# Another order of GpSimd's and ScalarE's small jobs in the first batch of an MLP, and a woven last pair of blocks

**Trace summary.** How to read it: one execution, slowest core, us unless ns; L and a number is a source line. 1 busy time by engine, 2 the same in 40 slices (tenths; PEclk the granted TensorE clock), 3 DMA queues, 4 the chain that set the end, 5 groups by cost and what they waited for, 6 DMA issues and landing times.

```text
span 924.6 us, 13394 instructions
## 1 busy us (share of the span) xinstructions
PE 898.8 (97%) x4617; PEld 520.2 (56%) x4617; DVE 699.3 (76%) x1201; ACT 404.8 (44%) x1044; POOL 421.2 (46%) x432
## 2 busy tenths in 40 slices
PE   8999999999999999999999999988999999999998
PEld 6888534444445888833444444433456666666664
DVE  5988888887766898878888886675768857766445
ACT  2473475555553166266565565435313221221211
POOL 0581115464431680111656763285857754552113
PEclk9999999999999999999999999999999999999999
DMA  9945323456867515401444576703041221211001
GB/s 331 343 133 175 99 62 91 81 87 129 194 167 187 206 57 192 116 12 35 79 82 95 104 179 169 241 26 83 23 109 47 40 41 46 40 37 51 1 1 46
DMA packets 159048, 97.98 MB, mean 106 GB/s; under 512 B 129922, under 2 KB 130562, under 8 KB 157956
## 3 DMA queue, kind: packets, MB, share of 16 engines
q1 hardware_dynamic: 158404, 96.50, 39.8%
q10 hardware_dynamic: 576, 0.62, 0.2%
HBM read 61.18 MB, written 4.19 MB: 71 GB/s over the span
## 4 chain that ended last, share of the span: by engine, by line
PE 72%; issue 8%; DVE 8%; POOL 7%; ACT 2%; DMA 2%; SPq 0%; DVEq 0%; POOLq 0%
PE pair L1405 14%; PE acc L1427 14%; PE pair L1504 13%; PE kvp L1339 10%; PE kvp L1449 6%; PE pair L1361 5%; PE acc L1449 4%; PE kvp L1441 2%; DVE qk_bias L1245 2%; POOL x L568 2%; PE acc L1351 1%; ACT ls L743 1%; POOL qk_bias L639 1%; DVE mx L855 1%; PE kvp L1382 1%
## 5 line engine op out<-in xcount | busy, mean ns | idle before, releaser
L1504 PE MATMUL pair<-mreg,qk_bias 128*128 128x512 f16 x768 | 181.9, 381 | 12.1 <-DVE qk_bias L1245 11.6
L1405 PE MATMUL pair<-mreg,hT 128*128 128x512 f16 x768 | 171.6, 379 | 2.7 <-DMA hT<-xs 2.7
L1405 PEld LDWEIGHTS pair<-mreg,hT 128*128 128x128 f16 x768 | 74.6, 98 | 96.6 <-issue 4.4
L1504 PEld LDWEIGHTS pair<-mreg,qk_bias 128*128 128x128 f16 x768 | 74.5, 98 | 91.6 <-DVE qk_bias L1245 15.7
L743 ACT ACTIVATE ls<-ls,ntop 128x64 f32<-128x64 f32 x512 | 125.2, 333 | 0.0
L717 ACT ACTIVATE qk_bias<-qk_bias,vec,dn_f 128x512 f32<-128x512 f32 x48 | 39.1, 814 | 177.1 <-DVE qk_bias L1023 177.1
L1427 PE MATMUL acc<-vreg,pt_hi 128*128 128x512 f16 x512 | 115.7, 379 | 0.7 <-DMA pt_hi<-ph 0.7
L639 POOL TENSOR_SCALAR qk_bias<-qk_bias,up 128x512 f16<-128x512 f32 x64 | 49.5, 773 | 124.8 <-ACT qk_bias L717 123.6
L1245 DVE SCALAR_TENSOR_TENSOR qk_bias<-qk_bias,up 128x512 f16<-128x512 f32 x64 | 73.0, 1141 | 40.2 <-POOL qk_bias L639 39.2
L578 POOL TENSOR_TENSOR ls<-ls,tot 128x1024 f32<-128x1024 f32 x32 | 61.2, 1913 | 74.6 <-DVE tot L1066 74.6
L1427 PEld LDWEIGHTS acc<-vreg,pt_hi 128*128 128x128 f16 x512 | 50.0, 98 | 61.3 <-DMA pt_hi<-ph 1.4
(11 more groups left out here) (173 smaller groups left out, 1515.8 us busy)
## 6 DMA issues: line engine op xcount, KB each, us to landing
vreg<-weights_dram SPq DMA_DIRECT2D x48, 512.0 KB, 5.4
ls<-w_dram SPq DMA_DIRECT2D x48, 256.0 KB, 2.9
mreg<-weights_dram SPq DMA_DIRECT2D x15, 512.0 KB, 5.9
x<-x_dram SPq DMA_DIRECT2D x4, 1024.0 KB, 5.9
vreg<-w_dram SPq DMA_DIRECT2D x4, 1024.0 KB, 5.5
mreg<-w_dram SPq DMA_DIRECT2D x4, 1024.0 KB, 7.4
y_dram<-x SPq DMA_DIRECT2D x16, 256.0 KB, 2.0
qk_bias<-rows_dram SPq DMA_DIRECT2D x2, 256.0 KB, 6.0
```

The costliest lines, as they stand in the source:

```text
L1405: last = t_.matmul(pairs[slot][:, grp * BLK:(grp + 1) * BLK], hT[:, slot, half * C + c, :], m16[:, grp * GH:(grp + 1) * GH, b, c, mhalf, : ...
L1504: last = t_.matmul(pairs[q // 2][:, (q % 2) * BLK:(q % 2 + 1) * BLK], gh[:, n % 2, half, q * P:(q + 1) * P], w[:, whalf], start=(r == 0 an ...
```

**Starting point.**

| | before |
|---|---|
| median of 3 runs | 926.77 us (925.56 to 929.31) |
| the profiled execution | 926.42 us |
| its span | 924.6 us |
| TensorE (PE) busy | 898.8 us, 97% |
| VectorE (DVE) busy | 699.3 us, 76% |
| GpSimd (POOL) busy | 421.2 us, 46% |
| ScalarE (ACT) busy | 404.8 us, 44% |
| mean granted clock of TensorE | 0.998 |

**Computes.**

```python
def _forward(x, ...):
    ...                                   # two layers of cross-attention
    h = _layer_norm(x, ln_mlp_scale, ln_mlp_offset)
    h = jax.nn.gelu(h @ w_fc1 + b_fc1, approximate=False) @ w_fc2 + b_fc2
    return x + h
```

**Change tried.** GpSimd's queue: in steps 2, 5, 8, ... the weight sums stand right behind the hi half and no longer behind the row work. The bias row is added to tiles 0 to 3 of batch 0 in steps 7, 13 and 15 (two tiles) in place of 12, 13, 14 and 15. ScalarE and VectorE split the sums 0 to 3 in steps 4, 7, 10 and 13 (before: 3, 6, 9, 12), and sum 4 in pair 0 of batch 1 (before: step 15 of batch 0). TensorE's order is another one in the last pair of all: a quarter of `fc2` stands between the fourth and the fifth product and one between the fifth and the sixth, and the seventh product comes ahead of the second half of `fc2(n - 1)`.

```diff
--- before.py
+++ after.py
@@ -39,8 +39,8 @@
 NE = 14
 PRODUCTS, SUMS = 7, 7
 SUM_STEPS = (2, 5, 8, 11, 14, 17, 20, 23)
-SUMS_AHEAD = 5
-SUM_PAIRS = (1, 3, 4)
+SUMS_AHEAD = 4
+SUM_PAIRS = (0, 1, 3, 4)
 (E_B11, E_B21, E_B22, E_T1, E_T2, E_T3, E_T4) = range(0, NE, 2)
 M_LOOKS = 6
 
@@ -639,6 +639,8 @@
                 g.tensor_scalar(gh[:, n % 2, 0], g32[:, n % 2], up[:, UP_G:UP_G + 1], 1.0,
                                 ALU.mult, ALU.mult).then_inc(s_ghi, 1)
                 e = row_step(b, f)
+                if n in SUM_STEPS:
+                    weight_sums(SUM_STEPS.index(n))
                 if b + 1 < B:
                     if e in (1, 2):
                         rstd_mlp(k + e - 1)
@@ -652,10 +654,17 @@
                         terms_lo(2 * b + e // 12, True)
                     if e in (7, 13):
                         terms_lo(2 * b + e // 13, False)
-                if n in SUM_STEPS:
-                    weight_sums(SUM_STEPS.index(n))
-                if f >= 12:
-                    add_crow_mlp(TPB * b + f - 12)
+                if b:
+                    if f >= 12:
+                        add_crow_mlp(TPB * b + f - 12)
+                else:
+                    if f == 7:
+                        add_crow_mlp(0)
+                    if f == 13:
+                        add_crow_mlp(1)
+                    if f == 15:
+                        add_crow_mlp(2)
+                        add_crow_mlp(3)
 
         @block.scalar
         def _(act):
@@ -812,8 +821,8 @@
                         w_hi(k)
                 if n in (6, 12):
                     terms_hi(n // 12)
-                if n % 3 == 0 and n:
-                    sums_hi(n // 3 - 1)
+                if n >= 2 and n - 2 in SUM_STEPS:
+                    sums_hi(SUM_STEPS.index(n - 2))
             for b in range(1, B):
                 for i in range(NF):
                     k = NF * (b - 1) + i
@@ -1266,8 +1275,8 @@
                 for k in late_blocks(f):
                     w_lo(k)
                 rows_step(0, f)
-                if f % 3 == 0 and f:
-                    sums_lo(f // 3 - 1)
+                if f >= 2 and f - 2 in SUM_STEPS:
+                    sums_lo(SUM_STEPS.index(f - 2))
             dve.wait_ge(s_xlo, ATT)
             for b in range(1, B):
                 for i in range(NF):
@@ -1487,6 +1496,48 @@
                     fc2(n - 1)
                 pe.wait_ge(s_comb, SUMS * k + 6)
                 product(b, acc[1], a22, E_T4)
+
+            def fc1_pair_woven(b, i):
+                k = NF * (b - 1) + i
+                n = FC * b + 2 * i
+                a11, a12 = vblk16[:, W1_OUT + i, :, 0:HB], vblk16[:, W1_OUT + i, :, HB:2 * HB]
+                a22 = vblk16[:, W1_OUT + NF + i, :, HB:2 * HB]
+                s1, s2, s3, s4 = (sum_halves(i)[:, :, r] for r in range(4))
+                if i == 0:
+                    pe.wait_ge(s_hm[b], 64)
+                if k:
+                    pe.wait_ge(s_comb, SUMS * (k - 1) + 3)
+                else:
+                    pe.wait_ge(s_gelu, FC - 1)
+                product(b, kvp[0], a11, E_B11)
+                if b == 1:
+                    pe.wait_ge(s_slo, i + 1)
+                if k:
+                    pe.wait_ge(s_comb, SUMS * (k - 1) + 4)
+                else:
+                    pe.wait_ge(s_gelu, FC)
+                product(b, kvp[1], s2, E_T2)
+                if k:
+                    fc2(n - 2, (0, 1))
+                else:
+                    fc2(n - 1, (0, 1))
+                    pe.wait_ge(s_xr, ATT)
+                product(b, acc[0], s1, E_T1)
+                pe.wait_ge(s_p1, k + 1)
+                product(b, kvp[0], a12, E_B21)
+                fc2(n - 2 if k else n - 1, (2,))
+                pe.wait_ge(s_comb, SUMS * k + 1)
+                product(b, kvp[1], s4, E_B22)
+                fc2(n - 2 if k else n - 1, (3,))
+                if k:
+                    pe.wait_ge(s_comb, SUMS * k)
+                product(b, acc[1], s3, E_T3)
+                if k:
+                    fc2(n - 1, (0, 1))
+                pe.wait_ge(s_comb, SUMS * k + 6)
+                product(b, acc[1], a22, E_T4)
+                if k:
+                    fc2(n - 1, (2, 3))
 
             def fc2(n, rows=range(TPB)):
                 b, r = divmod(n, FC)
@@ -1567,7 +1618,10 @@
                 fc2(f - 1)
             for b in range(1, B):
                 for i in range(NF):
-                    fc1_pair(b, i)
+                    if b + 1 == B and i + 1 == NF:
+                        fc1_pair_woven(b, i)
+                    else:
+                        fc1_pair(b, i)
             fc2(B * FC - 2)
             fc2(B * FC - 1)
```

**Effect.** The edit hardly moved the run time (-0.45%).

| | before | after |
|---|---|---|
| median | 926.89 us (925.56 to 929.31, 7 runs) | 922.94 us (922.49 to 923.64, 7 runs) |
| ratio | 1 | 0.9955 (95% interval 0.9943 to 0.9968) |
| profiled execution | 926.42 us | 923.13 us |
| its span | 924.6 us | 921.3 us |
| TensorE waits for the lo half (L1245 before, L1254 after) | 11.6 us in 9 waits, longest 3.6 | 6.9 us in 6 waits, longest 3.3 |

What follows compares the result with a forecast made beforehand. TensorE was taken to bound the kernel, so only its gaps could give time. The terms 1.2 + 0.4 + 1.3 + 0.65 - 0.7 made 2.9 us, so 923.9 us; the likeliest time was put at 923.5 us, range 919.5 to 927.5.

Steps and rivals of the forecast that it cites:

- The sums, put into the wait for the statistics: Batch 0, first gap: GpSimd's weight sums fill the wait, 2.9 us at best; slowed splits take about 1.7 us back, leaving 1.2.
- 0.4 us at the second gap: Batch 0: 0.4 us won, mostly from the clock no longer falling, with the bias row's 1.26 us now ahead of the hi half.
- The bias row that leaves step 12: Batch 0, step 12: the addition that leaves frees 1.26 us on the chain, entered as 1.3 us in the sum.
- 0.7 us lost by the split of sum 4 in pair 0: Batch 1, pair 0: sum 4 moves to where VectorE is busy, costing 0.7 us.
- The woven last pair: Tail: the fifth product and all that follows come about 0.65 us forward, inside the 1.06 us the last fc2 waits.
- the side-by-side cost: Both gaps: if the port cost less than assumed, each would give a microsecond more; hence 923.5 us as the likeliest time.
- The likeliest outcome: Whole kernel: a time within 0.5% of the kernel before, chance 0.62.

**Why the prediction held, and where a step of it failed.**

The main cause of the 4 us (926.89 to 922.94 us) is the place of the weight sums in GpSimd's queue: put there alone they made the kernel 923.63 us, and the change with everything but that took 926.65 us, as much as the kernel before. GpSimd then works on the sums while it waits for VectorE's row statistics, and the hi half that TensorE's next product needs comes sooner. The prediction was 923.5 us, from gaps of TensorE in batch 0 and the tail. Below, a wait "at step f" is TensorE's wait ahead of `fc2(f)` in batch 0, for the lo half that VectorE makes from GpSimd's hi half; the first gap is the wait at step 3, the second those at steps 8 and 9. Point by point:

- **The sums, put into the wait for the statistics, gain 1.2 us of 2.9 us at the first gap.** This held in its size and its kind. TensorE's wait at step 3 fell from 2.25 to 1.14 us. The additions run beside VectorE's work, which slows, and so the row statistics end 1.7 us later behind the hi half. The 1.7 us were forecast as two splits that go from 0.75 to 1.67 us each, which would be 1.8 us. In the trace it is four instructions with about 0.4 us each: the lo half (0.75 to 1.13 us), two splits (0.75 to 1.21) and the normalisation (0.54 to 0.95). That the total agrees to 0.1 us is in part luck. With the additions of one sum cut to a single column these four were back at 0.75 and 0.54 us and the next hi half came 1.74 us sooner. The Trainium skill, in "SBUF — State Buffer", "Who interferes with whom", says that a VectorE instruction with two SBUF inputs shares a read interface with a GpSimd instruction that reads SBUF and that one of them waits for the whole of the other. The trace agrees in kind: a split (0.75 us alone) and an addition (0.72 us alone) each take 1.1 to 1.2 us side by side.
- **0.4 us at the second gap, mostly the clock that no longer falls.** This step failed in its reason. The clock did fall (granted clock 0.69 in the window from 640 us; before, 0.66 in that from 645 us), at step 8 and no longer at step 9. The bias row's 1.26 us in step 7 was counted, but not that VectorE's split of sum 1, now in step 7 as well, runs beside GpSimd's small operation on the row statistics, which takes 1.13 us in place of 0.19, nor that the lo half of step 8 itself takes 1.13 us in place of 0.75 beside the sum. The three (1.26, 0.94 and 0.38 us) make 2.6 us, and step 8 waited 3.31 us (before 0.71), step 9 0.40 us (before 3.58). The two waits together went from 4.29 to 3.71 us and the group slowed by the clock from 4.26 to 4.41 us: 0.4 us gained, the size forecast, but by waits and not by the clock. That this number came out is luck.
- **The bias row that leaves step 12 frees 1.3 us.** Right for the bias row by itself: moved alone, it took the wait at step 13 from 1.76 to 0.52 us. As a term of the sum it was too large, for in the whole change the wait fell by 0.83 us, to 0.93 us. The later splits alone took it to 0.54 us too, so the two gains overlap.
- **0.7 us lost by the split of sum 4 in pair 0.** The mechanism was right, the term too small, and nothing was given for its size: it lost 1.2 us, as TensorE's wait for the second output tile grew from 0.22 to 1.41 us. The split (1.28 us) stands ahead of the second output tile in VectorE's queue, so nearly its whole length shows.
- **The woven last pair, 0.65 us.** In the trace 0.72 us, alone 0.74 us; the last `fc2` waits 0.62 in place of 1.06 us, and a break of about 0.25 us ahead of the `fc2` before it is closed.
- **Left out of the sum: batch 1.** The same reordering acts there. The fifth and the seventh of the sums counted from zero held the hi half of the next block, and the waits behind them, 0.32 us in pair 2 and 0.65 us in pair 5, are gone with the sums first and back without it.
- **Left out of the sum: step 4.** Its wait of 0.75 us is gone in the whole change, and also with all of it but the sums, and stays when the sums alone are moved. What does it is the later split of sum 0, since nothing else of the change acts so early (the bias row begins in step 7). That split (1.28 us) stood ahead of VectorE's lo half; without it the lo half begins 2.04 us behind the hi half in place of 3.24 us and takes 0.74 us in place of 1.75. The later splits alone give the same two times for the lo half (2.04 and 0.74 us), but with them the clock fell at step 3, so that TensorE had no wait at step 4 to lose.

The forecast sum was 2.9 us, with up to 2 us more if the side-by-side cost were smaller. It was not smaller. Over the stretch from the first to the last `fc2` 3.94 us were gained. What the sum lacked is 1.2 us of batch 1 and 0.9 us of step 4 (each wait with the short break that goes with it), less 0.5 us each for pair 0 and for step 13, which cost more and gave less than forecast. So the sum fell 1.1 us short, and two gains, of 2.1 us together, had no term in it. The likeliest time was put 0.4 us below the sum for a smaller side-by-side cost, which did not come; that 923.5 us lies within 0.6 us of the measured 922.94 us is luck to that extent. The likeliest outcome was called a change of at most 0.5%; the ratio of 0.9955 (0.9943 to 0.9968) is such a change, though its interval reaches past the bound.

With the sums moved alone step 8 waits 1.11 us and not 0.71 us, and this is the same cost: VectorE's lo half there takes 1.13 us in place of 0.75 us, and with that sum cut to a single column it took 0.75 us and TensorE waited 0.71 us. What stays open is why, of several waits between 2.1 and 2.9 us, some are followed by a fall of the clock and some are not.

**What to carry to other kernels.**

A job in an in-order queue that stands behind a wait for another engine should be looked at twice: putting it into the wait is free only if the engine that is waited for doesn't slow down under it. Here 2.9 us of GpSimd additions put under VectorE's work gained 1.1 us, as its splits went from 0.75 to about 1.2 us each. And a job moved from a slack step to a place ahead of a result that another engine waits for costs nearly its whole length there (a wait longer by 1.2 us for a split of 1.28 us), however small its share of busy time.

**What the runs showed of the hardware that had not been expected.**

A VectorE instruction of 1.25 us (the split of a weight sum, 128 x 1024) that began 0.17 us earlier made a GpSimd operation on 128 x 1 elements last 1.13 us in place of 0.19 us, in all three kernels in which the two stand side by side.

In batch 0 of the MLP, a TensorE wait of 2.1 to 2.9 us does not say whether the granted clock falls behind it. It fell to the lower level (1.2 GHz; groups of 12 matmuls of 4.05 to 4.45 us in place of 2.76 us, a part of each group at that level) behind waits of 2.09, 2.10, 2.25 and 2.26 us in four kernels. It did not behind waits of 2.25 us (the kernel before, at step 3), 2.26 us and 2.93 us (the change without the sums first, at steps 3 and 8). Behind the waits of 3.31 to 3.59 us (one in each of six profiles) it fell each time, and behind those of up to 1.76 us in none. Where it didn't fall at a wait of over 2 us, it fell at a later one: six of the eight profiles have one fall in batch 0 and two have two. A fall lengthens the group by 1.3 to 1.7 us, but part of it can come back where the next wait was for the VectorE and GpSimd chain anyway: behind a slow step 3 (4.32 and 4.45 us) the 0.75 us wait of step 4 was gone. Executions of one kernel differ as well: with the sums first alone the mean granted clock was 1.000 in one of five (921.74 us) and 0.998 or 0.999 in the others (923.45 to 924.23 us). The Trainium skill, in "TensorE: Matmul & The Clock Gate", "Part 1: The HAM clock gate (the "warmup" mystery)", says that the watching is free-running, so that the number of slow matmuls at a kernel's start differs from run to run of one kernel. The different outcomes behind nearly equal waits, here in the middle of a kernel, agree with that.
